# Expert weights fetched per tile by a register, and expert tiles computed transposed in 32-column tiles

## What was changed

The SBUF copies of all experts' weights become two buffers (`WGU`, `WD`), filled for each tile by SyncE, which reads the tile's expert into a register and uses it in the source address. GpSimd scales a tile's rows ahead (`ln_w`, `ln_b` and the score, in `XE`). Gate and up are computed with the weights as the stationary operand, 32 columns at a time, so that hidden values come out transposed and need no transposing; the down product follows one job earlier, so there is one "tile" job less, and the gather stands at `tile NS` + 4 in place of `tile NS+1` + 4. One column of scores is left instead of two. `mm4` is the old helper that splits a product into four of 32 columns.

```diff
-    ROW = D + 2
+    ROW = D + 1
-    for k in range(NS + 2):
+    for k in range(NS + 1):
         n = place(TILE0 + int(k * TILE_STEP), "tile", k)
...
-    GATHER = AT["tile", NS + 1] + 4
+    GATHER = AT["tile", NS] + 4
     GATHER_AT = {GATHER + 3 * t // 2: (t + NT - TB) % NT for t in range(NT)}
...
-        WGU = sb("WGU", [P, E, 2 * I])
-        WD = sb("WD", [P, E, IC, D])
+        WGU = sb("WGU", [P, 2, 2 * I])
+        WD = sb("WD", [P, 2, IC, D])
...
+            def load_gate_up(k):
+                experts[k] = sp.value_load(TEI[0:1, k:k + 1], min_val=0, max_val=E - 1)
+                for i, w in enumerate((gate_w, up_w)):
+                    sp.dma_start(WGU[:, k % 2, i * I:(i + 1) * I],
+                                 w[ds(experts[k], 1), :, :].rearrange("e d i -> d (e i)")).then_inc(wgu_in[k % 2], 16)
+            def load_down(k):
+                sp.dma_start(WD[:, k % 2, :, :],
+                             down_w[ds(experts.pop(k), 1), :, :].rearrange("e (c p) d -> p (e c) d", p=P)).then_inc(wd_in[k % 2], 16)
...
-                    if k == 0:
-                        sp.dma_start(WGU[:, :, 0:I], gate_w.rearrange("e d i -> d e i")).then_inc(w3_in, 16)
...
                 if kind == "gu" and k + 2 < NS:
-                    sp.wait_ge(misc_read, IX["gu", k] + 1)
+                    sp.wait_ge(xe_done, k + 1)
                     load_rows(k + 2)
+                    sp.wait_ge(misc_ps, IX["gu", k] + 1)
+                    load_gate_up(k + 2)
...
+            def scale_rows(k):
+                pool.wait_ge(xs_in[k % 2], (k // 2 + 1) * 16)
+                if k >= 2:
+                    pool.wait_ge(misc_ps, IX["tile", k - 2] + 1)
+                rows, score = XS[:, k % 2, 0:D], XS[:, k % 2, D:D + 1]
+                o.done(nc.gpsimd.tensor_tensor(XE[:, k % 2, :], rows, LNR[:, 0, :], ALU.mult))
+                o.done(nc.gpsimd.tensor_tensor(XE[:, k % 2, :], XE[:, k % 2, :], LNR[:, 1, :], ALU.add))
+                nc.gpsimd.tensor_scalar(XE[:, k % 2, :], XE[:, k % 2, :], score, None, ALU.mult).then_inc(xe_done, 1)
...
                 if kind == "tile":
                     if k < NS:
-                        last = nc.scalar.activation(XET[:, :], PS[:, 7, 3 * P:], ACT.Identity, bias=LNC[:, 1:2],
-                                                    scale=LNC[:, 0:1])
-                    if 1 <= k <= NS:
-                        last = nc.scalar.activation(HRT[:, :], PS[:, 7, P:3 * P], ACT.Copy)
+                        last = nc.scalar.activation(XET[:, :], PS[:, 7, D:D + P], ACT.Copy)
...
                 if kind == "tile":
-                    if k == 0:
-                        pe.wait_ge(w3_in, 16 * N_W3)
-                        pe.wait_ge(tile_expert, 1)
-                        load_expert(0)
-                    if k >= 2:
-                        expert = experts.pop(k - 2)
+                    if k >= 1:
+                        pe.wait_ge(wd_in[(k - 1) % 2], ((k - 1) // 2 + 1) * 16)
                         for i in range(IC):
-                            last = mm(PS[:, 7, 0:D], HRT[:, i * P:(i + 1) * P], WD[:, expert, i, :],
-                                      start=(i == 0), stop=(i == IC - 1))
-                    if 1 <= k <= NS:
-                        for i in range(IC):
-                            last = nc.tensor.transpose(PS[:, 7, (1 + i) * P:(2 + i) * P], HR[:, i * P:(i + 1) * P], IDF[:, :])
+                            last = mm4(PS[:, 7, 0:D], HR[:, i * P:(i + 1) * P], WD[:, (k - 1) % 2, i, :],
+                                       start=(i == 0), stop=(i == IC - 1))
                     if k < NS:
-                        pe.wait_ge(xs_in[k % 2], (k // 2 + 1) * 16)
-                        last = nc.tensor.transpose(PS[:, 7, 3 * P:], XS[:, k % 2, 0:D], IDF[:, :])
+                        pe.wait_ge(xe_done, k + 1)
+                        last = mm4(PS[:, 7, D:D + P], XE[:, k % 2, :], IDF[:, :], start=True, stop=True)
                 if kind == "gu":
-                    mm(PS[:, 7, :], XET[:, :], WGU[:, experts[k], :], start=True, stop=True).then_inc(misc_ps, 1)
-                    load_expert(k + 1)
-                    return
+                    pe.wait_ge(wgu_in[k % 2], (k // 2 + 1) * 32)
+                    for i in range(2 * IC):
+                        last = mm4(PS[:, 7, i * P:(i + 1) * P], WGU[:, k % 2, i * P:(i + 1) * P], XET[:, :], start=True, stop=True)
```

More of the change, by code:

```diff
@@ L67, in build_kernel @@
     ROUTE = LOGITS + 1
-    RANK = place(ROUTE + 8, "rank", 0) + 1
+    RANK = place(ROUTE + 7, "rank", 0) + 1
     TILE0, TILE_STEP = 86, 9.1
-    for k in range(NS + 2):
+    for k in range(NS + 1):
         n = place(TILE0 + int(k * TILE_STEP), "tile", k)
@@ L98, in build_kernel @@
     SCATTER_AT = {RANK + 19 + 3 * t // 2: t for t in range(NT)}
-    GATHER = AT["tile", NS + 1] + 4
+    WEIGHTS = RANK + 20
+    GATHER = AT["tile", NS] + 4
     GATHER_AT = {GATHER + 3 * t // 2: (t + NT - TB) % NT for t in range(NT)}
@@ L146, in build_kernel @@
         HR = U2[:, 256:512]
-        HRT = U2[:, 512:768]
+        XE = U2[:, 512:768].rearrange("p (s d) -> p s d", s=2)
         XET = U2[:, 768:896]
@@ L164, in build_kernel @@
         BVR = sb("BVR", [P, D])
+        LNR = sb("LNR", [P, 2, D])
         IDF = sb("IDF", [P, P])
@@ L201, in build_kernel @@
         x_in = [sem(f"x_in{c}") for c in range(NCH)]
-        f_in, w_in, w2_in, w3_in, consts, route_consts = sem("f_in"), sem("w_in"), sem("w2_in"), sem("w3_in"), sem("consts"), sem("route_consts")
+        f_in, w_in, w2_in, consts, route_consts = sem("f_in"), sem("w_in"), sem("w2_in"), sem("consts"), sem("route_consts")
         fac_bd, wqkv_ps, wqkv_ready, vst_zero = sem("fac_bd"), sem("wqkv_ps"), sem("wqkv_ready"), sem("vst_zero")
@@ L218, in build_kernel @@
         ys_out = [sem(f"ys_out{s}") for s in range(2)]
+        wgu_in = [sem(f"wgu_in{s}") for s in range(2)]
+        wd_in = [sem(f"wd_in{s}") for s in range(2)]
+        xe_done = sem("xe_done")
         yg_in, routed_add = sem("yg_in"), sem("routed_add")
@@ L224, in build_kernel @@
         block = ctx.enter_context(nc.Block())
-        N_F, N_W, N_W2, N_W3 = 6, 6, 3, 2 + IC
+        N_F, N_W, N_W2 = 6, 8, 3
         N_GROUP = 2 * NSLOT
@@ L295, in load_rows @@
                 sp.dma_start(XS[:, k % 2, :], slot_x[ds(k * P, P), :]).then_inc(xs_in[k % 2], 16)
+            experts = {}
+            def load_gate_up(k):
[6 more added lines that the diff above has]
+                             down_w[ds(experts.pop(k), 1), :, :].rearrange("e (c p) d -> p (e c) d", p=P)).then_inc(wd_in[k % 2], 16)
             for n in range(-LEAD, NGAP + 1):
@@ L304, in _ @@
                                      NMT[a * HG:(a + 1) * HG, :]).then_inc(nm_in, 16)
-                    if k == 0:
-                        sp.dma_start(WGU[:, :, 0:I], gate_w.rearrange("e d i -> d e i")).then_inc(w3_in, 16)
[L307 to L310, removed]
                 if kind == "gu" and k + 2 < NS:
-                    sp.wait_ge(misc_read, IX["gu", k] + 1)
+                    sp.wait_ge(xe_done, k + 1)
                     load_rows(k + 2)
-                if kind == "tile" and k >= 2:
+                    sp.wait_ge(misc_ps, IX["gu", k] + 1)
+                    load_gate_up(k + 2)
+                if kind == "tile" and k >= 1:
                     sp.wait_ge(misc_read, IX["tile", k] + 1)
-                    sp.dma_start(slot_y[(k - 2) * P:(k - 1) * P, :], YS[:, k % 2, :]).then_inc(ys_out[k % 2], 16)
-                if n == AT["tile", 0] - 3:
+                    sp.dma_start(slot_y[(k - 1) * P:k * P, :], YS[:, k % 2, :]).then_inc(ys_out[k % 2], 16)
+                    if k + 1 < NS:
+                        load_down(k + 1)
+                if n == WEIGHTS:
+                    sp.wait_ge(tile_expert, 1)
+                    for k in range(2):
+                        load_gate_up(k)
+                        load_down(k)
+                if n == AT["tile", 0] - 8:
                     sp.wait_ge(scat_out, 16 * NT)
@@ L452, in _ @@
                     add_output(k)
+                if n == AT["tile", 0] - 3:
+                    pool.wait_ge(w_in, 16 * N_W)
+                    scale_rows(0)
+                if kind == "gu" and k + 1 < NS:
+                    scale_rows(k + 1)
                 if n in (-12, -8):
@@ L478, in _ @@
                         for s in range(2):
-                            pool.wait_ge(ys_out[s], 16 * ((NS + 1 - s) // 2))
+                            pool.wait_ge(ys_out[s], 16 * ((NS + s) // 2))
                         pool.wait_ge(scat_out, 16 * NT)
@@ L501, in _ @@
             act.dma_start(BVR[:, :], bv.rearrange("h d -> (h d)").partition_broadcast(P)).then_inc(w_in, 16)
+            for k, t in enumerate((ln_w, ln_b)):
+                act.dma_start(LNR[:, k, :], t.partition_broadcast(P)).then_inc(w_in, 16)
             act.wait_ge(consts, 2)
@@ L580, in read_job @@
                     if k < NS:
```

(75 more changed lines are left out.)

## The computation

```python
normed = _layernorm(hidden_states, ln_w, ln_b)
xf = normed.reshape(-1, h)                       # 4096 x 128
logits = xf @ router_w                           # 8 experts
top_idx = jnp.argmax(logits, axis=-1)
top_score = jax.nn.sigmoid(jnp.max(logits, axis=-1))

def body(acc, ew):
    g, u, d, e = ew                              # 128x256, 128x256, 256x128, all f32
    w = jnp.where(top_idx == e, top_score, 0.0)[:, None]
    xe = xf * w
    hmid = jax.nn.silu(xe @ g) * (xe @ u)
    return (acc + hmid @ d, None)
routed, _ = jax.lax.scan(body, jnp.zeros_like(xf), (gate_w, up_w, down_w, jnp.arange(E)))
shared = jax.nn.silu(xf @ sh_gate) * (xf @ sh_up) @ sh_down
```

## Where the time went without the edit

| what | value |
|---|---|
| time, median of 3 runs | 644.24 us (642.28 to 645.72) |
| profiled execution: its time, its span | 642.04 us, 640.3 us |
| TensorE busy (share of span) | 557.4 us (87%) |
| VectorE busy | 426.2 us (67%) |
| ScalarE busy | 370.4 us (58%) |
| GpSimd busy | 213.4 us (33%) |
| mean granted TensorE clock | 0.966 of full speed |
| HBM read, written | 23.08 MB, 15.67 MB |
| mean DMA rate over the span | 61 GB/s |

### Profiler output for the unedited kernel

One profiled execution on the slowest core, in us unless ns is written; L12 is line 12 of the kernel. 1 busy time (PEld: TensorE's weight loads), 2 busy tenths in 40 slices (PEclk: granted clock), 3 DMA queues, 4 the chain that ended last, 5 costly groups with the idle time before them and its releaser, 6 DMA issues. The chain is left out here.

```text
span 640.3 us, 18871 instructions
## 1 busy us (share of the span) xinstructions
PE 557.4 (87%) x8111; PEld 265.4 (41%) x8111; DVE 426.2 (67%) x806; ACT 370.4 (58%) x533; POOL 213.4 (33%) x278
## 2 busy tenths in 40 slices
PE   3369889899999999999999999999999999999960
PEld 1135334444544454444444544444444444444420
DVE  4846798487876667777776657867677777776100
ACT  1312056655676766766667667665666656664750
POOL 6994646856031410300402403000000000105775
PEclk9779899899999999999999999999999999999995
DMA  6592242144200020222210201222200000001114
GB/s 145 145 291 51 82 119 67 52 130 119 64 23 15 15 64 17 66 72 76 73 39 14 65 14 50 73 73 64 64 19 14 15 15 19 9 7 35 52 51 135
DMA packets 44534, 40.25 MB, mean 63 GB/s; under 512 B 7267, under 2 KB 36515, under 8 KB 44451
## 3 DMA queue, kind: packets, MB, share of 16 engines
q1 hardware_dynamic: 39427, 33.85, 18.6%
q0 software_dynamic: 2048, 4.23, 2.2%
q10 hardware_dynamic: 2976, 0.96, 0.8%
HBM read 23.08 MB, written 15.67 MB: 61 GB/s over the span
## 5 line engine op out<-in xcount | busy, mean ns | idle before, releaser
L681 DVE TENSOR_REDUCE MXP<-PS 128x1 f32<-128x512 f32 x512 | 338.3, 687 | 156.6 <-PE PS L839 154.1
L554 ACT ACTIVATE U<-PS 128x1024 f32<-128x1024 f32 x256 | 256.9, 1026 | 103.7 <-PE PS L839 103.4
L839 PE MATMUL PS<-KS,QS 96*32 96x512 bf16 x2240 | 216.3, 390 | 27.0 <-DMA KS<-split_scr 15.8
L839 PE MATMUL PS<-QS,KS 99*32 99x512 bf16 x2048 | 156.7, 379 | 1.4 <-ACT U L554 1.0
L998 PE MATMUL PS<-U,VST 128*32 128x256 f32 x2048 | 155.2, 381 | 0.6 <-ACT U L554 0.6
L839 PEld LDWEIGHTS PS<-KS,QS 96*32 96x32 bf16 x2240 | 57.7, 95 | 149.7 <-DVE MXP L681 96.9
L998 PEld LDWEIGHTS PS<-U,VST 128*32 128x32 f32 x2048 | 64.2, 111 | 44.4 <-issue 6.3
L428 POOL TENSOR_TENSOR RES<-RES,U 128x256 f32<-128x256 f32 x16 | 11.6, 727 | 199.0 <-DVE U L816 199.0
L839 PEld LDWEIGHTS PS<-QS,KS 99*32 99x32 bf16 x2048 | 57.0, 97 | 44.6 <-issue 6.5
L401 POOL CAST NMP<-NMF 128x16 bf16<-128x16 f32 x48 | 9.8, 205 | 148.9 <-DVE NMF L688 146.8
L958 PE MATMUL PS<-WGU,U 128*128 x78 | 43.8, 644 | 6.3 <-ACT NMT L595 4.1
(11 more groups left out here) (128 smaller groups left out, 478.9 us busy)
## 6 DMA issues: line engine op xcount, KB each, us to landing
QS<-split_scr SPq DMA_DIRECT2D x48, 128.0 KB, 3.4
split_scr<-PARTS SPq DMA_DIRECT2D x14, 384.0 KB, 3.2
KS<-split_scr SPq DMA_DIRECT2D x42, 128.0 KB, 3.2
U<-slot_x SPq DMA_DIRECT2D x39, 65.0 KB, 1.8
slot_y<-U SPq DMA_DIRECT2D x39, 64.0 KB, 1.5
slot_x<-U SPq DMA_DIRECT2D x1, 2275.0 KB, 14.1
RES<-in_x_dram SPq DMA_DIRECT2D x8, 256.0 KB, 6.3
out_dram<-RES SPq DMA_DIRECT2D x3, 512.0 KB, 3.2
```

The source lines that it names most:

```text
L554: nc.scalar.activation(PR[:, (v % 2) * 2 + hp], PS[:, 2 * hp:2 * hp + 2, :], ACT.Exp, scale=SCALE).then_inc(p_done, 1)
L681: nc.vector.tensor_reduce(MXP[:, i % 2, j // 2, j % 2:j % 2 + 1], PS[:, 4 + j % 2, :], AX.X, ALU.max).then_inc(a_max, 1)
L839: last = mm(dst[cols], lhsT[:, cols], rhs, **flags)
```

## Expected

The prediction took TensorE to set the pace where tiles run and GpSimd's gathers and adds to carry the end. From 644 us it took 9 us for the tiles and 8.75 us for the tail: 626 us, range 615 to 640.

## Timing with the edit

Faster: a run takes 6.2% less time than it did.

The changed kernel takes 604.38 us (median of 4 runs, 602.34 to 605.84), the one before 644.22 us (642.28 to 645.72) beside it: ratio 0.9381, 95% interval 0.9342 to 0.942. The profiled execution's span falls from 640.3 to 600.6 us. TensorE is busy for 530.2 us in place of 557.4, VectorE for 422.7 in place of 426.2, ScalarE for 348.9 in place of 370.4, GpSimd for 270.8 in place of 213.4; HBM reads rise from 23.08 to 35.38 MB. From 150 to 550 us the granted TensorE clock is 1.00 in both traces, so the clock is no part of the difference there.

What follows compares the result with a forecast made beforehand.

Steps and rivals of the forecast that it cites:

- What bounds the kernel: Where tiles run, TensorE (busy 87% of the span) sets the pace; behind the last tile, GpSimd's gathers and adds carry the end.
- The gain per tile: Tile jobs on TensorE: 97.1 us of old work against 66.6 us of new, counted as 0.2 to 0.3 us per tile, about 9 us.
- The first reason: Tile jobs on TensorE: the old groups overlap each other and their neighbours, so part of the 30 us was already hidden.
- The second reason: Tile jobs: VectorE's row maxima keep nearly TensorE's pace and will take the rest of the 30 us.
- the paper's 30 us: Tile jobs on TensorE: busy time removed, 97.1 us, less busy time added, 66.6 us, before the cut to about 9 us.
- The price of 0.244 us per product: Seven new 32-column products per tile, priced from the shared expert's down product: 64 groups in 15.6 us; 66.6 us in all.
- The tail: Behind the last tile: the gather starts 10 gaps earlier, so 7 issues of 1.25 us are done ahead, 8.75 us gained.
- The transfers and the scaling: Weight transfers per tile and GpSimd's three short scaling operations per tile: most of a tile's period is slack.
- the 61 GB/s: Weight transfers: mean rate on the queues, given for 384 KB per tile as grounds for their slack.
- The way to the slow side: Tiles' register load and in-order queues cost TensorE 0.7 us per tile, 27 us, ending at about 653 us; slower 0.11.

## Looking back

### Why the prediction was right in its direction and wrong in its size

**The main cause.** Of the 39.8 us, 29.8 came from the stretch in which the tile jobs stand between the attention's products, and 8.9 from the tail. In the stretch the main cause is that the products take 32 stationary columns at a time, in an order that has two transposes per tile less. With the 128-column products put back into the changed kernel, and nothing else, it took 626.57 in place of 604.38 us, and the stretch was 21.5 us longer. The split alone is not worth that much: put into the old order, with the register off TensorE, it shortened the stretch by only 7.9 us (412.02 to 404.08). Gate-and-up gained the same in both orders (10.4 and 11.1 us), but the tile job lost 2.6 us in the old order, whose three transposes took 0.65 us in four parts in place of 0.42, and gained 10.5 us in the new one, which has one. Of these 10.5 us some 4 may come from the way that one transpose is done, as a product with the identity, which no run separates. The rest of the 29.8 us, 8.3 us, is what the kernel with the 128-column products put back still has over the one before: 5.6 us in the gaps of the tile jobs (two transposes less, and no register on TensorE), 2.3 us in the gaps behind gate-and-up, 0.9 us around the tile job that is gone, less about 0.5 us elsewhere. The 2.3 us have the size of VectorE's second product of the hidden values, which takes 0.42 in place of 0.48 us 39 times; no run changed it alone. With the register alone taken off TensorE, in the old kernel, the stretch was 3.3 us shorter.

**What bounds the kernel: right in the main.** The prediction said that TensorE sets the pace and that a job delays every later gap. The gain is spread over the tiles, about 0.74 us for each (0.40 us in the gap of the tile job, 0.28 and 0.06 us in the two from gate-and-up on). Only the last of these, and a part of the tile job's earlier start, go by VectorE.

**The gain per tile: the step that failed.** The prediction set 97.1 us of old products against 66.6 us of new ones, 30 us, and then cut this to 0.2 to 0.3 us per tile, 9 us, because the old groups overlap and because VectorE's row maxima would take the rest. The stretch gave 29.8 us. The first reason looked at overlap from the wrong side: what counts is the time from the start of the product ahead of a job to the start of the one behind it, and there the 128-column jobs were worse than their busy time. They began 0.59 and 0.54 us behind the product ahead; in the changed kernel it is 0.44 and 0.43 us. (Of the 0.59, 0.06 us was the register: without it the old job began at 0.53 us. With the 128-column products put back into the changed kernel it was 0.53 and 0.54 us, so the form makes 0.1 us in each job.) Part of the late start stood as idle time of 0.4 to 0.5 us before the weight loads in the old timeline, put down to "issue", and the prediction did not count it. The second reason had VectorE's idle time against it: in front of the row maxima it was idle for 156.6 us in the old kernel, nearly all in wait of TensorE, and TensorE waited for the maxima for only 10.4 us (9.9 after). VectorE had room for what TensorE gave back: its idle time there fell to 129.6 us.

**That the paper's 30 us came true is partly luck.** The price of 0.244 us per product came from a job of eight of them in a row. In the short tile jobs the seven take 81.5 us in all, 0.30 us each in busy time, so busy time fell by 15.6 us only. The missing gain came from what no sum of busy times holds: the earlier starts, the register taken off TensorE (3.3 us in the old kernel) and VectorE's shorter product.

**The tail: right, in size and cause.** The prediction had 7 gathers of 1.25 us, 8.75 us. The stretch from the last maxima to the end fell from 50.04 to 41.18 us, and with the gather alone put back by 10 gaps it was 50.04 us again and the kernel took 613.95 us. The count is right too: 14 gathers in place of 7 were issued ahead of the last maxima.

**The transfers and the scaling: right.** They were said to have slack; no wait of TensorE for them shows, and a weight transfer lands in a median of 2.1 to 2.3 us. The reason given was weaker than the outcome: the 61 GB/s in it is what was moved on average, not a limit, and by it 384 KB would take 6.4 us of the 9.8 us from one tile to the next. The way to the slow side, 0.7 us per tile lost to in-order queues, did not come about.

**What stays open.** The runs show what the 32-column form gives, not how its two parts inside TensorE divide (the later start of about 0.1 us per job and the 0.2 us per job within it) between weight loads that overlap less and a change of form in the stream. A kernel with 128-column products and a transpose in place of the identity product was not tried, nor VectorE's shorter product alone. A 32-column product with the register in its operand was not tried either, so nothing here says what that would cost.

### What to carry to other kernels

Judge a job that is put between other products by the starts of its neighbours in the timeline, with and without it, and not by the busy time of its group: here busy time fell by 15.6 us and the stretch by 29.8. In a stream of products with 32 stationary columns, try the split on a 128-column product too, even if it needs four times the instructions: gate-and-up gained about 0.28 us per tile by it in both orders. Do not split transposes without a trial: three of them in four parts took 0.65 us in place of 0.42, so the split paid in the tile job only once two of them were gone. And where a chain of fixed issues carries the end (32 gathers of 1.25 us), starting it earlier is worth about the issues that are done ahead of its next wait (7 issues, 8.9 us).

### What the runs showed of the hardware

One product that uses the whole array was faster in four parts. The gate-and-up product of 128 x 512 f32 outputs, with the same operands, took 1.05 us from its first matmul to the next product in two instructions of 128 columns and 0.86 us in eight of 32 columns, and the gap in which it stands fell by 0.27 us on average. A transpose was not: 128 x 128 f32 took 0.11 us as a transpose with others behind it, and 0.22 us as an identity product in four parts. Four times the instructions (32 in place of 8) in the transposed form did not cost either: 0.87 us against 1.08. Weight loads show where some of it may lie: a load of 128 f32 columns for these products took about 190 ns and one of 32 columns about 110 ns, so four small ones take longer in sum, but the first of them began 0.22 us behind the start of the product ahead and the large one 0.53 us behind it. Weights of 384 KB per tile, fetched through a register 39 times, raised HBM reads by 12.3 MB and cost no time that the trace shows.
